# Patch embedding one pair at a time, early loads reordered, image keys drained by two operations, second expert bias on VectorE

## The chip, the cores and the metric

The kernel runs on one core of a Trainium2 chip. Its time is the device time of one execution in microseconds; lower is better. The engines are TensorE (PE; PEld for its weight loads), VectorE (DVE), ScalarE (ACT), GpSimd (POOL) and SyncE (SP), which here only issues DMAs. They run side by side and are ordered by semaphores.

## What is computed

One early-fusion block over 16 images and 16 texts of 128 tokens, width 256, all in float32:

```python
y = einsum(patches(x), W) + b + pos              # 64 tokens per image, 768 values each
h = concat([y, txt], axis=1)                     # 16 x 192 tokens
n = layernorm(h)
w = floor(24 + 96 * sigmoid(signal(n[:, -1], n[:, -2], alpha)))   # one width for all
a = softmax(where(|i - j| <= w // 2, q k^T / 4, -1e30)) v         # 16 heads of 16
h = h + (per-head W_o of a) @ Wfc + bfc
f = layernorm(h)
e = argmax(f @ Wr + br);  g = softmax(f @ Wr + br)[e]             # 8 experts
out = h + g * (gelu(f @ W1[e] + b1[e]) @ W2[e] + b2[e])
```

## The kernel before

**Stages.** Two images with their texts are a pair; there are 8. A pair has three tiles of 128 tokens: T0 and T1 (the two texts) and TI (both images). The attention stage has 6 steps a pair (48), two for each tile, 8 heads a step. The expert stage runs over 31 tiles of 128 tokens that were sorted by expert through a table in DRAM.

**Order of the work.** TensorE's order is written out by hand. A step has three slots, A, B and C, and `FILLS` says which small works ("fills") stand in each: XT (transposes of the normalised rows), K, Q, V (projections), TT, ONT, FC (output), XF, LG (router), RK (ranks), IMG (image rows). Each fill takes the next of four PSUM banks in a ring (banks 4 to 7); the engine that reads it raises the bank's semaphore, and the fourth fill behind it waits for that. ScalarE and VectorE read the fills in the same order. `FIRST` holds the fills ahead of step 0.

**The start.** SyncE issues all loads in one queue (lines 452 to 483): small columns, token weights with the first half of the patches in three parts, the rows of the second bias, the other patches, two texts, 16 blocks of the output weights (line 470, behind GpSimd's zeroing), the remaining weights, and last the distances for the mask (line 477) and the expert selectors. TensorE embeds all patches: 24 matmuls of 512 columns, in two halves of 12, transposed (line 613), the second half mixed with `FIRST`; ScalarE adds bias and position (line 952), and the fill IMG transposes a pair back (line 644), ScalarE copying it to `h` (line 995). VectorE clears V buffers and banks, computes the fluctuation signal from the last two text rows (lines 1101 to 1117), rounds the second bias to three bf16 rows (lines 1126 to 1130), and makes the mask (line 1282), which 16 DMAs set into `mask_rows` (line 522). A matmul record in the trace is half of a float32 matmul: 12 embedding matmuls are 24 records.

**A step.** `scores` sets the mask into PSUM (line 720) and adds the products (lines 728, 737, 740). VectorE takes negated maxima (line 1184), ScalarE the exponentials (line 964), TensorE transposes the probabilities (lines 752, 757), VectorE and ScalarE copy them, and `values` multiplies by V two steps later. The keys are drained by VectorE into even and odd heads: a text by two operations of 256 elements (line 1162), an image by four of 128 (line 1158). GpSimd normalises (lines 1452 to 1457) and adds the output bias to the residual rows (line 1462). Router and ranks run on VectorE between the maxima.

**A tile of the expert stage.** `up` (line 854), the transposes of the tile after next (line 822), and `down`: one bf16 matmul of the expert's selector with the bias rows (line 864), then 8 matmuls (line 871). VectorE multiplies by the gate and adds the residual rows in one operation (line 1397), GpSimd scatters the result.

## Time and profile before

| | us |
|---|---|
| runs | 583.33, 585.12, 587.36 (median 585.12) |
| profiled execution | 583.45 |
| its span, first to last instruction | 581.6 |
| TensorE busy | 542.5 (93%) |
| VectorE, ScalarE, GpSimd busy | 293.7, 272.5, 193.4 |

The span is shorter than the execution's own time by what lies around it. A record's duration of TensorE includes the way through the array, so durations of neighbours overlap; the distance between starts is the rate.

### The profile page before, as it was taken

How to read it: one execution, taken by the hardware profiler on the slowest of the kernel's cores; microseconds unless marked ns; L12 is line 12 of the kernel's file. 1: busy time of each engine (PE TensorE's matmuls, PEld its weight loads, DVE VectorE, ACT ScalarE, POOL GpSimd, SP SyncE). 2: the span in 40 equal slices, each digit the busy share in tenths (PEclk: the TensorE clock that was granted, in tenths of full speed). 3: DMA queues.
4: the chain of work that ended last, by engine and by line, in shares of the span. 5: the costliest groups of instructions: out<-in, count | busy, mean ns of one | idle time of the engine just before them, and what ended most of it. 6: DMA issues, size and time to landing. Idle time of an engine off the chain costs nothing.

```text
span 581.6 us, 16528 instructions
## 1 busy us (share of the span) xinstructions
PE 542.5 (93%) x6184; PEld 451.5 (78%) x6185; DVE 293.7 (50%) x856; ACT 272.5 (47%) x875; POOL 193.4 (33%) x236
## 2 busy tenths in 40 slices
PE   5988999999999999999999899889999999999992
PEld 2455878777687787777876698789999999999981
DVE  7536797786987879878789535101111111111100
ACT  1135767675575666656665554133333333333330
POOL 2504062171551715517115344322222222222211
PEclk9998999999999999999999999999999999999997
...
GB/s 266 197 70 96 14 102 62 107 41 28 101 62 105 37 34 101 59 93 43 25 103 26 335 103 102 149 392 150 178 195 200 195 209 219 192 189 207 81 12 0
DMA packets 28836, 70.93 MB, mean 122 GB/s; under 512 B 10363, under 2 KB 16532, under 8 KB 23654
## 3 DMA queue, kind: packets, MB, share of 16 engines
...
## 4 chain that ended last, share of the span: by engine, by line
PE 68%; DVE 11%; SPq 6%; DMA 5%; ACT 5%; issue 3%; POOL 1%; POOLq 0%
PE bank L854 17%; PE bank L871 15%; PE bank L654 6%; PE bank L752 5%; ACT prob L964 4%; PE bank L728 3%; PE bank L775 3%; PE bank L659 3%; PE bank L674 3%; DMA slot_table<-meta,slot_i 2%; PE bank L720 2%; PE bank L757 2%; SPq L522 2%; DMA w_sb<-in_w 1%; DVE nmax L1184 1%
## 5 line engine op out<-in xcount | busy, mean ns | idle before, releaser
L964 ACT ACTIVATE prob<-bank,nmax 128x192 f32<-128x192 f32 (+1 forms) x384 | 130.6, 431 | 72.6 <-DVE nmax L1184 71.0
L1050 ACT ACTIVATE hidT<-bank,w_sb 128x128 f32<-128x128 f32 x248 | 70.7, 369 | 147.8 <-PE bank L854 147.8
L854 PEld LDWEIGHTS bank<-tokT,w_sb 128*128 128x128 f32 x992 | 115.5, 192 | 6.2 <-issue 2.4
L854 PE MATMUL bank<-tokT,w_sb 128*128 128x128 f32 x992 | 116.8, 275 | 3.7 <-DMA w_sb<-in_w 2.4
L871 PE MATMUL bank<-w_sb,hidT 128*128 x496 | 112.8, 380 | 0.0
L871 PEld LDWEIGHTS bank<-w_sb,hidT 128*128 128x128 f32 x496 | 91.6, 190 | 11.6
L1184 DVE TENSOR_REDUCE nmax<-bank 128x2 f32<-128x384 f32 (+1 forms) x192 | 85.0, 504 | 27.2 <-PE bank L728 20.6
L1514 POOL DMA_INDIRECT out<-y_sb,tmeta x31 | 31.1, 1004 | 141.5 <-DVE y_sb L1397 140.3
L1397 DVE SCALAR_TENSOR_TENSOR y_sb<-bank,tmeta,rows_sb 128x256 f32<-128x256 f32 x31 | 15.0, 483 | 95.8 <-PE bank L871 93.4
L752 PE MATMUL bank<-cst,prob 128*128 128x128 f32 x384 | 57.2, 281 | 2.9 <-ACT probT L971 2.2
L1309 DVE COPY tokT<-bank 128x256 f32<-128x256 f32 x31 | 13.1, 423 | 90.2 <-PE bank L822 90.2
L654 PE MATMUL bank<-xT,wqkv_sb 128*128 128x128 f32 x384 | 52.5, 280 | 4.1 <-DVE kz_odd L1158 1.4
L654 PEld LDWEIGHTS bank<-xT,wqkv_sb 128*128 128x128 f32 x384 | 46.6, 191 | 9.0 <-DVE kz_odd L1158 2.3
L752 PEld LDWEIGHTS bank<-cst,prob 128*128 128x128 f32 x384 | 42.6, 141 | 12.9 <-ACT probT L971 4.3
L1466 POOL TENSOR_SCALAR rstd<-mv 128x1 f32<-128x1 f32 x24 | 5.7, 236 | 134.1 <-DVE mv L1218 134.1
L1191 DVE COPY probT<-bank 128x384 f32<-128x384 f32 x96 | 49.4, 544 | 1.7 <-PE bank L752 1.6
L1482 POOL DMA_INDIRECT rows_sb<-rows_scratch,tmeta x31 | 30.5, 983 | 15.0 <-issue 9.0
L613 PE MATMUL bank<-w_sb 128*128 128x512 f32 x48 | 24.9, 655 | 6.4 <-DMA w_sb<-in_patches 6.4
L1468 POOL TENSOR_SCALAR hx<-hx,mv,rstd 128x256 f32<-128x256 f32 x24 | 29.9, 1244 | 2.5
L1457 POOL TENSOR_SCALAR xhat<-h,mv,rstd 128x256 f32<-128x256 f32 x24 | 29.2, 1228 | 0.9
...
L674 PE MATMUL bank<-wf_sb,onT 128*128 128x256 f32 x96 | 24.7, 380 | 0.0
(192 smaller groups left out, 714.4 us busy)
## 6 DMA issues: line engine op xcount, KB each, us to landing
...
```

The costliest lines, as they stand in the source:

```text
L654: last = mm(ps[:, 128 * m:128 * m + 128], wqkv_sb[:, k, c + 128 * m:c + 128 * m + 128], xT[:, k, 128 * t:128 * t + 128], start=(k == 0), s ...
L674: last = mm(ps[:, 0:D], onT[:, t, k, :], wf_sb[:, k, :], start=(k == 0), stop=(k == 1))
L752: last = nc.tensor.transpose(ps[:, 128 * c:128 * c + 128], prob[:, k % 2, g, 128 * c:128 * c + 128], eye)
L854: last = mm(up_ps[r][n][:, 128 * (f % 4):128 * (f % 4) + 128], w1_sb[:, c, k * FF + 128 * f:k * FF + 128 * f + 128], tokT[:, r, k, :], sta ...
L871: last = mm(dst, hidT[:, r, k, :], w2_sb[:, bass.ds(e, 1), k, :].rearrange("p a n -> p (a n)"), start=False, stop=(k == FT - 1))
L964: last = a_(prob[:, k % 2, g, c], S[g][:, c], ACT.Exp, bias=nmax[:, g, i:i + 1])
L1050: last = a_(hidT[:, r, f, :], up_ps[r][n][:, 128 * (f % 4):128 * (f % 4) + 128], ACT.Gelu, bias=w1_sb[:, c, 2 * FF + f:2 * FF + f + 1])
L1184: v.tensor_reduce(nmax[:, g, :], S[g][:, 0:2 * n].rearrange("p (a n) -> p a n", a=2), AXX, ALU.max, negate=True).then_inc(maxed, 1)
L1191: last = v.tensor_copy(probT[:, g, :], bank_of(key)[:, 0:384])
L1468: q.tensor_scalar(hx[:, t, D:2 * D], hx[:, t, 0:D], mv2[:, t, 0:1], rstd2[:, t:t + 1], ALU.subtract, ALU.mult).then_inc(xf_ready, 1)
L1482: q.indirect_dma_start(rows_sb[:, t, :], None, rows_dram[0:EARLY_BATCHES * SEQ, :] if early else rows_dram, bass.IndirectOffsetOnAxis(ap=t ...
L1514: q.indirect_dma_start(out, bass.IndirectOffsetOnAxis(ap=tmeta[:, u, 0:1], axis=0), y_sb[:, r, :], None, bounds_check=TOK - 1, oob_is_err= ...
```

## The change

- Embedding: IMG of a pair is now 6 matmuls, with the patches as weights and the token weights as 256 moving columns, straight to token rows. Pair 0 stands in `FIRST`, pair 1 in step 0, the others in the last step of a pair, two pairs ahead. VectorE adds the sum of bias and position while it copies (`image_rows`). The transposed buffer is gone.
- Loads: they are issued in another order; ScalarE issues token weights, projection weights and one small column load. The output blocks come as one block-diagonal array, the mask distances in bf16 and already laid out, the second bias as 8 broadcast rows, patches in three pieces. The table's padding is written later.
- Start: 14 bf16 matmuls on ones stand ahead of the embedding. V buffers are set by GpSimd, banks are not cleared, the mask is made in place by two operations, K and Q of T1 move to `FIRST`, V of TI and the product of the output weights (WF) move into steps 0 and 2.
- Keys of TI: the matmuls write image by image, and two operations of 256 elements drain them.
- Second bias: the bf16 matmul is gone; VectorE loads the tile's expert number, and one operation makes gate times bias plus residual before the down result is there; a second adds gate times that result.

```diff
-FIRST = [("IMG", 0, 0), ("XT", 0, T0), ("XT", 0, T1), ("K", 0, T0), ("Q", 0, T0), ("XT", 0, TI), ("K", 0, TI),
-         ("V", 0, T0), ("V", 0, TI), ("IMG", 1, 0)]
+FIRST = [("IMG", 0, 0), ("XT", 0, T0), ("XT", 0, T1), ("K", 0, T0), ("Q", 0, T0), ("K", 0, T1), ("Q", 0, T1),
+         ("XT", 0, TI), ("K", 0, TI), ("V", 0, T0)]
...
+    r = [key for key in r if key not in FIRST]
+    if P == 0:
+        r += {(0, "B"): [("V", 0, TI)], (0, "C"): [("IMG", 1, 0)], (2, "C"): [("WF", 0, 0)]}.get((j, slot), [])
...
-            sp.dma_start(bias_f[0][0:3 * E, :], b_rows).then_inc(biasrow_in, 16)
-            sp.dma_start(patch_sb[:, 1, :, :], patches[1]).then_inc(embed_in[-1], 16)
+            sp.dma_start(last2, txt_last).then_inc(last_in, 16)
+            sp.dma_start(alpha_c, alpha.partition_broadcast(128)).then_inc(last_in, 16)
             for b in range(2):
                 sp.dma_start(h[:, b, :], txt[b]).then_inc(text_in[b], 16)
...
-            for i in range(H):
-                r = 16 * (i % 8)
-                sp.dma_start(diag_sb[r:r + 16, i // 8, r:r + 16], wo_blocks[i]).then_inc(diag_in, 16)
+            sp.dma_start(patch_sb[:, 0, :, :], patches[:, 0, :, :]).then_inc(patch_in[0], 16)
+            sp.dma_start(cst[:, :], const).then_inc(const_in, 16)
+            sp.dma_start(posb_bc[:, :], pos.partition_broadcast(128)).then_inc(pos_in, 16)
+            sp.dma_start(btok_bc, b_tok.partition_broadcast(128)).then_inc(pos_in, 16)
+            sp.dma_start(dist_sb, dist).then_inc(dist_in, 16)
+            sp.dma_start(bv_bc[:, :], b_v.partition_broadcast(128)).then_inc(bv_in, 16)
+            sp.dma_start(patch_sb[:, 1, :, :], patches[:, 1, :, :]).then_inc(patch_in[1], 16)
+            sp.dma_start(bfc_bc[:, :], b_fc.partition_broadcast(128)).then_inc(weights_in, 16)
+            sp.dma_start(diag_sb, wo_diag).then_inc(weights_in, 16)
             sp.dma_start(wfc_raw, w_fc).then_inc(weights_in, 16)
-            sp.dma_start(bv_bc[:, :], b_v.partition_broadcast(128)).then_inc(weights_in, 16)
-            sp.dma_start(bfc_bc[:, :], b_fc.partition_broadcast(128)).then_inc(weights_in, 16)
-            sp.dma_start(wqkv_sb[:, :, :], w_qkv).then_inc(weights_in, 16)
             sp.dma_start(br_bc[:, :], b_r.partition_broadcast(128)).then_inc(weights_in, 16)
             sp.dma_start(wr_sb[:, :, :], w_r).then_inc(weights_in, 16)
-            sp.dma_start(dist_sb, dist).then_inc(weights_in, 16)
-            sp.dma_start(sel_sb[:, :, :], sel).then_inc(experts_in, 16)
-            sp.wait_ge(zeroed, 3)
-            sp.dma_start(table_dram.rearrange("(p n) c -> p (n c)", p=128),
-                         pad_rows.bitcast(I32)).then_inc(pads_out, 16)
-            sp.dma_start(rows_dram[TOK:TOK + 1, :], zero_row).then_inc(pads_out, 16)
             def place_text_v(P, b):
...
-            sp.wait_ge(set_dve, 4)
-            for g in range(4):
-                for c in range(4):
-                    sp.dma_start(mask_rows[32 * g:32 * g + 32, c, :], mask[32 * c:32 * c + 32, :]).then_inc(mask_in, 16)
+            load_text(1)
             place_text_v(0, 0)
             place_image_v(0)
-            load_text(1)
-            sp.wait_ge(mask_in, 256)
-            sp.wait_ge(pads_out, 32)
-            sp.wait_ge(patch_done, 4)
-            sp.wait_ge(set_pe, 2)
-            sp.wait_ge(set_dve, 4)
+            sp.dma_start(patch_sb[:, 2:NP, :, :], patches[:, 2:NP, :, :]).then_inc(patch_in[2], 16)
+            sp.dma_start(b2_bc[:, :, :].rearrange("p e n -> p (e n)"), b2.partition_broadcast(128)).then_inc(b2_in, 16)
+            sp.wait_ge(zeroed, 2)
+            sp.dma_start(table_dram.rearrange("(p n) c -> p (n c)", p=128),
+                         pad_rows.bitcast(I32)).then_inc(pads_out, 16)
+            sp.dma_start(rows_dram[TOK:TOK + 1, :], zero_row).then_inc(pads_out, 16)
             def tile_meta(s, r):
                 row = sp.value_load(tile_row[0:1, bass.ds(s, 1)], min_val=0, max_val=TABLE - 128)
...
+                if e == 1:
+                    sp.wait_ge(pads_out, 32)
+                    await_filled(sp, ("WF", 0, 0))
+                    sp.wait_ge(set_dve, 5)
+                if e >= 4:
+                    await_filled(sp, ("IMG", min(e + 1, NP - 1), 0))
...
-            def embed(g, m, k):
-                return mm(bank[2 * g + m][:, :], wtok_sb[:, k, 128 * m:128 * m + 128], patch_sb[:, g, k, :],
-                          start=(k == 0), stop=(k == KD - 1))
...
-                .then_inc(set_pe, 1)
+            pe.wait_ge(ones_set, 1)
+            wide_ones = ones_b[:, :].rearrange("p (a e) -> p a e", a=1).broadcast_to([128, 4, 128])
+            for i in range(14):
+                mm(bank[0][:, :].rearrange("p (a e) -> p a e", a=4), ones_b[:, :], wide_ones, start=True, stop=True)
...
                 if kind == "IMG":
-                    pe.wait_ge(patch_evac, 2 if P < NP // 2 else 4)
-                    for k in range(2):
-                        last = nc.tensor.transpose(ps[:, 128 * k:128 * k + 128], yT[:, k, 128 * P:128 * P + 128], eye)
+                    pe.wait_ge(patch_in[min(P, 2)], 16)
+                    for k in range(KD):
+                        if k in TOK_PARTS:
+                            pe.wait_ge(tok_in[TOK_PARTS.index(k)], 16)
+                        last = mm(ps[:, 0:D], patch_sb[:, P, k, :], wtok_sb[:, k, :], start=(k == 0),
+                                  stop=(k == KD - 1))
                 if kind == "XT":
                     pe.wait_ge(xhat_ready, 3 * P + t + 1)
...
+                        if (kind, t) == ("K", TI):
+                            dst = ps[:, 0:256].rearrange("p (i m n) -> p m i n", i=2, m=2)[:, m, :, :]
                         for k in range(2):
-                            last = mm(ps[:, 128 * m:128 * m + 128], wqkv_sb[:, k, c + 128 * m:c + 128 * m + 128],
...
+                if kind == "WF":
+                    pe.wait_ge(weights_in, 80)
+                    for t in range(2):
+                        last = mm(ps[:, D * t:D * t + D], diag_sb[:, t, :], wfc_raw[:, t, :], start=True, stop=True)
                 if kind == "TT":
...
                 wait(pe, exped, 4 * k)
-                if k == 0:
-                    pe.wait_ge(mask_in, 256)
+                if k == 4:
...
-            for key in FIRST[8:]:
+            for key in FIRST:
+                if key == ("XT", 0, T0):
+                    pe.wait_ge(set_dve, 1)
+                    mm(bank[1][:, 0:2], ones_f[0:BATCH, :], fluct[0:BATCH, :], start=True, stop=True).then_inc(set_pe, 1)
+                    pe.wait_ge(const_in, 32)
+                if key == ("K", 0, T0):
+                    pe.wait_ge(proj_in, 16)
                 fill(key)
-            pe.wait_ge(diag_in, 16 * H)
-            pe.wait_ge(patch_evac, 1)
-            for t in range(2):
-                last = mm(bank[0][:, D * t:D * t + D], diag_sb[:, t, :], wfc_raw[:, t, :], start=True, stop=True)
-            last.then_inc(set_pe, 1)
-            pe.wait_ge(set_act, 3)
...
                 dst = down_ps[:, 0:D]
-                mm(dst, sel_sb[:, bass.ds(e, 1), :].rearrange("p a n -> p (a n)"), bias_rows[:, :],
-                   start=True, stop=False)
                 for k in range(FT):
...
-            act.wait_ge(small_in, 80)
+            for c, (lo, hi) in enumerate(zip(TOK_PARTS, TOK_PARTS[1:])):
+                act.dma_start(wtok_sb[:, lo:hi, :], w_tok[:, lo:hi, :]).then_inc(tok_in[c], 16)
+            act.dma_start(cols[:, 2:6], b_qk).then_inc(const_in, 16)
+            act.dma_start(wqkv_sb[:, :, :], w_qkv).then_inc(proj_in, 16)
+            act.wait_ge(last_in, 32)
             a_(tmp_c, alpha_c, ACT.Exp, scale=-1.0).then_inc(set_act, 1)
...
-                link(v.memset(vals[p][0:64, :, V_LEFT_ODD, :, :], 0.0))
-            for b in RING:
-                link(v.memset(bank[b][:, :], 0.0))
-            dve.wait_ge(small_in, 80)
-            v.tensor_copy(eye_b[:, :], eye)
-            v.tensor_copy(upper_b[:, :], cst[:, C_UPPER:C_UPPER + 128])
-            v.tensor_copy(tok_f[:, :], cst[:, C_TOK:C_TOK + 3])
...
+            ln1(0, [T0, T1])
...
+            def image_rows(key):
+                P = key[1]
+                await_filled(dve, key)
+                if P == 0:
+                    dve.wait_ge(pos_in, 32)
+                    link(v.tensor_tensor(posb_bc[:, :], posb_bc[:, :], btok_bc, ALU.add))
+                wait(dve, hb_ready, 3 * P)
+                wait(dve, xhat_ready, 3 * P)
+                drained_inc(v.tensor_tensor(h[:, TI, :], bank_of(key)[:, 0:D], posb_bc[:, :], ALU.add), key)
...
                     if t == TI:
-                        for i in range(2):
-                            last = v.scalar_tensor_tensor(
-                                z[:, i, :, lo:lo + 64], ps[:, :, 64 * i:64 * i + 64], par_,
-                                b.rearrange("p (m n) -> p m n", n=1).broadcast_to([128, 2, 64]), ALU.mult, ALU.add)
+                        last = v.scalar_tensor_tensor(
+                            z.rearrange("p b m n -> p (b m) n")[:, :, lo:lo + 64],
+                            bank_of(key)[:, 0:256].rearrange("p (a n) -> p a n", a=4), par_,
+                            b.rearrange("p (a n) -> p a n", n=1).broadcast_to([128, 4, 64]), ALU.mult, ALU.add)
...
+            dist4 = dist_sb.rearrange("p (c n) -> p c n", c=4)
             for key in FIRST:
+                if key == ("XT", 0, T0):
+                    ln1(0, [TI])
+                    dve.wait_ge(set_pe, 1)
+                    link(v.tensor_tensor(tmp_d, bank[1][:, 1:2], one_minus, ALU.mult))
+                    v.scalar_tensor_tensor(signal, bank[1][:, 0:1], sig_a, tmp_d, ALU.mult, ALU.add)\
+                        .then_inc(set_dve, 1)
+                if key == ("K", 0, T1):
+                    dve.wait_ge(dist_in, 16)
+                    dve.wait_ge(set_act, 2)
+                    link(v.tensor_scalar(tmp_d, tmp_c, 1.0, None, ALU.add))
+                    link(v.reciprocal(tmp_c, tmp_d))
+                    link(v.tensor_scalar(width, tmp_c, MAX_W - MIN_W, MIN_W, ALU.mult, ALU.add))
+                    v.tensor_scalar(mask_rows[:, :, 0:384], dist4[:, :, 0:384], width, BIG, ALU.is_gt, ALU.mult)\
+                        .then_inc(set_dve, 1)
+                if key == ("V", 0, T0):
+                    v.tensor_scalar(mask_rows[:, :, 384:640], dist4[:, :, 384:640], width, BIG, ALU.is_gt, ALU.mult)\
+                        .then_inc(set_dve, 1)
+                    dve.wait_ge(bv_in, 16)
+                    dve.wait_ge(vals_set, 1)
                 drain(key)
...
+                gate = tmeta[:, u, 1:2].bitcast(F32)
+                e = dve.value_load(tile_expert[0:1, bass.ds(s, 1)], min_val=0, max_val=E - 1)
+                wait(dve, scattered[r], (s - r) * 8)
+                v.scalar_tensor_tensor(y_sb[:, r, :], b2_bc[:, bass.ds(e, 1), :].rearrange("p a n -> p (a n)"),
+                                       gate, rows_sb[:, q, 0:D], ALU.mult, ALU.add).then_inc(b2_added, 1)
+                dve.wait_ge(b2_added, s + 1)
                 dve.wait_ge(down_done, s + 1)
-                wait(dve, scattered[r], (s - r) * 8)
-                v.scalar_tensor_tensor(y_sb[:, r, :], down_ps[:, 0:D], tmeta[:, u, 1:2].bitcast(F32),
-                                       rows_sb[:, q, 0:D], ALU.mult, ALU.add).then_inc(y_ready, 1)
+                v.scalar_tensor_tensor(y_sb[:, r, :], down_ps[:, 0:D], gate, y_sb[:, r, :], ALU.mult,
+                                       ALU.add).then_inc(y_ready, 1)
             def tile(s, r, q, u, ahead=True):
...
             normalise(0, [TI], 2)
-            pool.wait_ge(weights_in, 112)
+            pool.wait_ge(weights_in, 80)
             for t in range(3):
                 add_bias(0, t)
-            pool.wait_ge(pads_out, 32)
+            pc(q.memset(vals[1][:, :, :, :, :], 1.0))
+            q.memset(vals[1][64:128, :, V_LEFT_EVEN, :, :], 0.0)
+            q.memset(vals[1][0:64, :, V_LEFT_ODD, :, :], 0.0).then_inc(vals_set, 1)
+            pool.wait_ge(vals_set, 2)
+            pc(q.memset(pad_rows, 0.0))
+            q.memset(zero_row, 0.0).then_inc(zeroed, 1)
+            q.tensor_copy(pad_rows.bitcast(I32).rearrange("p (n c) -> p n c", c=2)[:, :, 0],
```

## Rows read from the trace of the kernel before

**Rows 1.** The page, part 1: busy time and share of each engine.

```profile
PE 542.5 (93%) x6184; PEld 451.5 (78%) x6185; DVE 293.7 (50%) x856; ACT 272.5 (47%) x875; POOL 193.4 (33%) x236
```

**Rows 2.** Windows: busy time, granted clock, DMA share, GB/s, in three stretches.

```profile
0.00:20.00 20.00, 13.60 (x27) 5.83 (x29) 14.35 (x44) 1.83 (x3) 2.94 (x12) 1.00 0.75 248
200.00:250.00 50.00, 48.52 (x778) 38.93 (x777) 40.61 (x116) 32.92 (x106) 20.91 (x27) 1.00 0.28 62
420.00:460.00 40.00, 40.00 (x285) 37.87 (x285) 4.54 (x10) 12.88 (x46) 11.93 (x12) 1.00 0.61 203
```

**Rows 3.** Chain of waits, first 70 us: start, us, what.

```profile
19.55 6.78 DMA w_sb<-in_dist
```

**Rows 4.** Timeline of the start: start, us, engine line operation, count.

```profile
6.40 13.15 PE L613 MATMUL bank<-w_sb 128*128 128x512 f32 x24 [6.40 <-DMA w_sb<-in_patches]
...
8.63 7.71 SPq L470 DMA_DIRECT2D w_sb<-in_wo_blocks  x16
...
12.02 0.84 DVE L1106 TENSOR_SCALAR w_sb<-w_sb,cols 16x256 f32<-16x256 f32 x2 [1.23 <-POOL cols L1446]
...
14.71 0.15 DVE L1113 TENSOR_TENSOR cols<-w_sb,cst 16x1 f32<-16x1 f32 x1
...
27.59 10.15 SPq L522 DMA_DIRECT2D mask_rows<-mask  x16
...
39.13 0.17 PEld L720 LDWEIGHTS bank<-mask_rows,eye_b 32*32 32x32 bf16 x16 [1.18 <-ACT wf_sb L1021]
```

**Rows 5.** Windows around the first fall of TensorE's clock, columns as rows 2.

```profile
46.00:48.00 2.00, 0.37 (x4) 0.13 (x2) 2.00 (x5) 1.71 (x6) 1.81 (x3) 1.00 0.40 168
50.00:52.00 2.00, 2.00 (x24) 0.84 (x28) 0.51 (x2) 0.00 (x0) 2.00 (x3) 0.50 0.03 8
```

**Rows 6.** Groups by line, first 40 us: count, busy us, mean ns, idle before.

```profile
L1457 POOL TENSOR_SCALAR xhat<-h,mv,rstd 128x256 f32<-128x256 f32 x3 | 3.7, 1229 | 0.2
...
L1462 POOL TENSOR_TENSOR hb<-h,bfc_bc 128x256 f32<-128x256 f32 x3 | 2.3, 801 | 0.0
...
L1453 POOL TENSOR_TENSOR rstd<-rstd,neg_half 128x2 f32<-128x2 f32 (+1 forms) x2 | 1.3, 650 | 0.2
...
L1142 DVE BATCH_NORM_STATS2 stats<-h 128x6 f32<-128x256 f32 x3 | 1.2, 418 | 2.0 <-ACT h L995 2.0
...
L995 ACT ACTIVATE h<-bank 128x256 f32<-128x256 f32 x2 | 0.8, 382 | 1.9 <-PE bank L644 1.9
...
L1282 DVE TENSOR_SCALAR mask<-w_sb,cols 128x640 bf16<-128x640 f32 x1 | 0.6, 643 | 0.0
```

**Rows 7.** Timeline of TensorE's weight loads 220.5 to 258 us.

```profile
221.06 0.31 PEld L728 LDWEIGHTS bank<-kz_odd,qT 32*128 32x128 f32 x8 [0.17 <-issue]
...
248.90 0.97 PEld L654 LDWEIGHTS bank<-xT,wqkv_sb 128*128 128x128 f32 x8 [0.58 <-DVE kz_even L1158]
...
256.55 0.29 PEld L644 LDWEIGHTS bank<-cst,yT 128*128 128x128 f32 x2
```

**Rows 8.** Timeline of VectorE in the same stretch.

```profile
222.11 1.94 DVE L1184 TENSOR_REDUCE nmax<-bank 128x2 f32<-128x384 f32 x4
...
233.36 1.95 DVE L1184 TENSOR_REDUCE nmax<-bank 128x2 f32<-128x384 f32 x4 [0.21 <-PE bank L728]
...
243.52 0.87 DVE L1162 SCALAR_TENSOR_TENSOR kz_even<-bank,cst,cols 128x256 f32<-128x256 f32 x2
...
247.72 1.13 DVE L1158 SCALAR_TENSOR_TENSOR kz_even<-bank,cst,cols 128x128 f32<-128x128 f32 x4 [0.34 <-PE bank L654]
```

**Rows 9.** Timeline of one expert tile (446 to 458 us).

```profile
448.87 0.48 DVE L1397 SCALAR_TENSOR_TENSOR y_sb<-bank,tmeta,rows_sb 128x256 f32<-128x256 f32 x1 [3.12 <-PE bank L871]
...
452.36 0.27 PE L864 MATMUL bank<-bias_rows,sel_sb 128*128 128x256 bf16 x1
...
452.47 3.62 PE L871 MATMUL bank<-w_sb,hidT 128*128 x16
...
456.22 0.48 DVE L1397 SCALAR_TENSOR_TENSOR y_sb<-bank,tmeta,rows_sb 128x256 f32<-128x256 f32 x1 [3.14 <-PE bank L871]
```

265 lines of the change are left out of this document (104 added, 161 removed).

## The prediction

> **What bounds it now.** I read the page first. TensorE is busy 93% of the span, its weight loads 78%, VectorE 50% [rows 1]. A share over the whole span hides the stages, so I then read the stretches: in the start TensorE works 13.6 of 20 us, in a stretch of the attention stage 48.5 of 50, with VectorE at 40.6, and in the expert stage 40.0 of 40, with VectorE at 4.5 [rows 2]. So an instruction taken from TensorE in the expert stage is worth its whole length, one added in the attention stage costs nearly its whole length, and the start can give time back without any work going away. Third, the chain of waits of the start and its timeline: 16 small DMAs of the output weights take SyncE's queue 7.71 us, the last load that the mask waits for (dist) lands 6.78 us after its issue at 19.55, and the mask is then copied into place by 16 DMAs, 10.15 us of queue from 27.59 on. The first mask matmul, where the 48 attention steps begin, stands at 39.13 [rows 3, 4]. The patch embedding (24 records, 13.15 us from 6.40 on, and as many later) is done for all pairs in that time.
>
> **The start.** Removed: the 16 + 16 DMAs, the rounding of the second bias, the embedding of pairs 1 to 7, two memsets of V buffers and four of banks on VectorE. What decides now, step by step (all times are estimates):
> - Data of pair 0, by the shapes in the diff: token weights 0.79 MB, patches 0.39, text 0.29, plus what shares the engines with them, some 0.4 MB of projections: 1.9 MB. The 20 us stretch moved 248 GB/s in the mean, which would be 7.6 us [rows 2]; issue now begins with them, on two queues, so I take 7.0, the last part of the weights last.
> - Embedding of pair 0: six matmuls of 256 columns, 12 records. Sixteen such records take 3.45 us between the starts of the expert rows (452.47, and the same spacing to the next group), 0.216 each [rows 9]: 2.6 us, ends 9.6.
> - VectorE: the last rows' chain ran 12.02 to 14.86, 2.84 us [rows 4]; from about 6.2 it ends at 9.0. Eight constant copies and three operations of the sigmoid, 1.5: 10.5. Position sum and image rows, two operations of 256 elements at about 0.44 (two took 0.87) [rows 8]: 11.4.
> - Statistics 0.42 and aggregation about 0.2 [rows 6]: 12.0. GpSimd's rstd 0.65 and about 0.25, xhat 1.23 [rows 6]: 14.1. Two transposes and a ScalarE copy of 0.38 [rows 6], 0.8 with handoffs: 14.9. K of the image, 8 records, 0.97 in a like row [rows 7]: 15.9. Its drain 0.9 [rows 8]: 16.8. Four handoffs not counted, 0.7: scores at 17.5.
> - Beside it, the mask. Before, 640 elements took 0.643 us, 1.0 ns each [rows 6]. The first of two operations has 1536 elements, so 1.5 us, from about 13: 14.6; K of text 1 follows, 15.5, under the 16.8. The second (1024, 1.0 us) stands ahead of V and of the first maxima: I charge 0.3.
> The Trainium skill, page "VectorE: DVE Perf Modes", section "What auto-detection actually checks", says that a one-source operation whose tensors are all 16-bit and in SBUF can run several elements per cycle. The old mask read f32, so no row shows this; by the rule both operations would be some 1.8 us shorter together and the 0.3 would vanish.
> So the attention steps begin at 17.5 in place of 39.13: **21.6 us less**. Bounds: if dist (0.66 MB, with 3.5 MB up to it) comes at the mean 248 GB/s it lands at 14.1, and mask, two drains and V follow: about 20, 19 us less. If the handoffs are free and the data come sooner: 16, 23 less. Loads issued by ScalarE have no row; like SyncE's they are taken at half a microsecond each (7.71 for 16) [rows 4], and ScalarE has nothing else to do there, 1.83 us of 20 [rows 2]. The V memsets and table pads on GpSimd stand behind its xhat and bias sums, and only the second pair's xhat comes after them.
>
> **Pair 0's steps.** The combined output weights (4 records of 256 columns, 0.9) move in here; V of the image and the embedding of pair 1 (0.9 + 2.6) take the place of K and Q of text 1 (1.0 + 1.0) in step 0, where TensorE waits for the exponentials: 0.1. With the 0.3 above: **+1.3**.
>
> **The embedding of pairs 2 to 7** moves to the last slot of a pair's last step. It takes the place of two transposes of 0.22 together [rows 7], and 12 records are 2.58: +2.36, six times, +14.2 if TensorE alone counted. But VectorE is late just behind that slot: its chain from the router to 233.36 has its first idle 0.21 there, and it takes the maxima at 222.11, where the scores' weight loads began at 221.06 and a score matmul takes half a microsecond, so they lay there 0.55 us [rows 7, 8]. The longer slot lets VectorE finish the router ahead, at the cost of the image rows (0.42, on ScalarE before, 0.38 [rows 6]), which fit in the slot's own tail. I credit 0.55 each time a router stands there, 5 times: 2.8. Sum **+11.4**, bounds +14.2 (no credit) and +6 (VectorE's chain alone sets the two steps behind the slot, in which it has no idle for 11 us, and only 1 us of each slot is paid).
>
> **Image keys.** TensorE waits for this drain in each pair: the next weight load is 0.58 late behind four operations of 1.13 [rows 7, 8]. Two of 256 elements take 0.87 [rows 8]. 0.26 × 7 pairs: **−1.8**; bounds 0 and −2.
>
> **Second bias.** The bf16 bias matmul begins at 452.36, the next at 452.47: 0.11 us, 31 tiles, **−3.4** [rows 9]. VectorE gets a register load and a 0.48 us operation per tile. It idles 3.1 us ahead of its result in a tile of 7.35 [rows 9], while the down matmuls run, so both hide; without that cover they would cost 31 × 0.5 = 15 us for the operation alone. What a register load costs on VectorE no row shows; up to 2.6 us it is hidden, as the result itself is needed only behind the next tile's up matmuls. Bounds −3.4 and 0.
>
> **Sum.** −21.6 + 1.3 + 11.4 − 1.8 − 3.4 = −14.1. The profiled execution took 583.45 (span 581.6), so 569.3. The median shown, 585.12, is 1.7 above it: **forecast 571**.
>
> **Rivals.**
> A, the start pays less (chance 0.17). TensorE's part of the start is 2.6 + 4 us of keys and queries; if data or VectorE's now longer list ahead of the image rows come 6 us late, and the slot has no credit: −15.6 + 1.3 + 14.2 − 1.8 − 3.4 = −5.3, 580. For it: eight loads are now wanted in the first 10 us. Against: issue was the queue's limit before, not bytes.
> B, slower (0.06): the clock. Between 46 and 48 us TensorE worked 0.37 of 2 us; between 50 and 52 its granted clock is 0.50, that is 1.2 GHz, and the same work takes twice its time [rows 5]. Now the start consists of short groups with waits between. If the low level lasted from the start through pair 0's steps, some 8 + 30 us of TensorE work would double; a third of it hidden in waits, that is +25: 596. It decides from 20 us of work at 1.2 GHz on. Against: the 14 matmuls on ones ahead of the embedding, and that the old start at full grant had waits of its own.
> The Trainium skill, page "TensorE: Matmul & The Clock Gate", section "What's actually happening", says that the slow clock is the default state and that work of the engine lifts it; the fall in these rows agrees, and by that rule the start would run partly slow and end a few us late, as in A.
> C, more comes back (0.12): the attention stage was bound by VectorE around the router, +6 in place of +11.4: 565.
> D, the bias on VectorE is not hidden (0.03): +15 on 571, 586, and shown by TensorE waiting for y_sb.
> The forecast as it stands has 0.62.
>
> **Numbers.** Forecast's own range 566 to 577; with A and C, 563 to 580. About 1% (5.9 us) is what can be told from no change. Below 579.3: the forecast, C and a half of A lie there, 0.62 + 0.12 + 0.09 = 0.83. Within 1%: the rest of A, and D, 0.11. Slower: B, 0.06.
>
> **What would show it.** First mask matmul near 17.5 (16 to 20); the six last steps of a pair 1.8 longer each; the wait for the key drain 0.3 or gone; the tile period 7.24 in place of 7.35; no bf16 bias in it; TensorE's clock at 1.0 from 10 us on but for one dip. A first mask matmul behind 24, a clock of 0.5 over 10 us or more, or a tile period above 7.35 would make the prediction wrong.

## Result, and the profile after

The changed kernel takes 580.07 us (median of 20 runs, 578.08 to 584.04), the kernel before 583.88 on the same chip (20 runs): ratio 0.9942, interval 0.9927 to 0.9957. In two later comparisons, on other chips, the same kernel gave 0.9912 (0.988 to 0.9944) and 0.9931 (0.9905 to 0.9958). The profiled executions differ by 5.4 us, 583.45 against 578.08, where the forecast had 14.1. The one after the change is the fastest of its 20 runs and the one before lies near its median, so the traces show more gain than the medians do (3.8 us). The prediction's own sign of being wrong, a first mask matmul behind 24, came (24.17); a tile period of 7.24 came too. The forecast of 571 (563 to 580) was 9 us too low.

The page of the kernel after, part 1, against [rows 1]:

```profile
PE 540.7 (94%) x6199; PEld 458.3 (80%) x6200; DVE 302.8 (53%) x865; ACT 266.3 (46%) x863; POOL 197.8 (34%) x240
```

Its windows, columns as [rows 2], the start cut into pieces (the columns hold, for TensorE, its weight loads, VectorE, ScalarE and GpSimd in turn, the busy us and the number of records; then the granted clock, the DMA share and GB/s):

```profile
0.00:20.00 20.00, 14.10 (x56) 9.11 (x57) 9.60 (x43) 2.93 (x7) 9.08 (x17) 0.83 0.70 227
0.00:6.40 6.40, 5.36 (x14) 1.84 (x15) 0.48 (x5) 1.43 (x2) 2.32 (x8) 1.00 0.55 154
6.40:10.90 4.50, 0.00 (x0) 0.00 (x0) 2.34 (x10) 0.06 (x1) 1.22 (x3) 0.77 1.00 389
10.90:16.10 5.20, 5.18 (x13) 3.94 (x13) 3.69 (x18) 0.00 (x0) 3.59 (x4) 0.54 0.82 253
200.00:250.00 50.00, 49.08 (x782) 39.84 (x774) 38.38 (x108) 30.67 (x100) 17.58 (x24) 1.00 0.24 57
410.00:450.00 40.00, 40.00 (x280) 37.77 (x279) 7.72 (x17) 13.69 (x48) 11.93 (x12) 1.00 0.61 204
```

The two later stages are as full as before. The start is not: for 4.5 us TensorE does nothing while every DMA engine is busy (share 1.00), and the 5.2 us behind it are worked at a granted clock of 0.54. The chain of waits (start, us, what) says the same, and with the timeline below it answers [rows 3, 4]:

```profile
2.58 8.29 DMA w_sb<-in_patches
...
10.92 5.20 PE bank L615 x12
...
17.36 3.82 PE bank L629 x32
...
22.25 1.13 PE bank L629 x8
23.38 0.86 PE bank L634 x4
```

```profile
16.67 0.42 DVE L1092 TENSOR_TENSOR h<-bank,posb_bc 128x256 f32<-128x256 f32 x1
...
18.85 1.23 POOL L1422 TENSOR_SCALAR xhat<-h,mv,rstd 128x256 f32<-128x256 f32 x1
...
19.88 0.62 DVE L1258 TENSOR_SCALAR mask_rows<-w_sb,cols 128x1536 bf16<-128x1536 bf16 x1
...
24.17 0.14 PEld L701 LDWEIGHTS bank<-mask_rows,eye_b 32*32 32x32 bf16 x16 [0.33 <-issue]
```

The first mask matmul stands at 24.17 in place of 39.13. I then took the starts of all 48 steps, that is of each step's first mask weight load, from both traces, and the differences close the account of the span (581.6 to 576.0, -5.6):

| where | forecast | measured |
|---|---|---|
| start | -21.6 | -15.0 |
| pair 0, without its last slot | +1.3 | -0.4, 0.2 of it keys (the clock hides some 1.4, see below) |
| embedding in the last slot of pairs 0 to 5 | +11.4 | +14.5 (2.37, then 5 x 2.42) |
| image keys, pairs 1 to 6 (7 with pair 0) | -1.8 (7) | -1.5 (6 x 0.25) |
| a stall in pair 2 | none | -1.3 |
| steps 0 and 1 behind the slot | in the 11.4 | -0.3 |
| expert stage | -3.4 | -1.7 |

Two of these terms are the luck of the two profiled executions and not the change: the stall in pair 2, and a fall of the clock in step 2 of pair 0. In the trace before the clock is at 0.50 from 49.18 to 52.59, inside that step, and the eight records of its scores take 1.66 us; in the profile after there is no such fall:

```profile
49.81 1.66 PE L728 MATMUL bank<-kz_even,qT 32*128 32x384 f32 x8
```

```profile
34.97 0.93 PE L709 MATMUL bank<-kz_even,qT 32*128 32x384 f32 x8
```

The step takes 6.85 before, 6.37 after, and 7.82 in a repeat of the changed kernel that has the fall. So a fall costs this step 1.45 us, and without it pair 0 would stand near +1.0 (an estimate), close to the forecast +1.3. Of the 5.4 us between the profiles 1.3 and some 1.4 are these two.

### The profile page after: what moved, and what is told of

Its sections match the earlier page's. It is cut to its first block, busy times and chain, and to the rows that moved or that the text cites. A ratio compares the mean times of both kernels' runs of the same rounds, so it can differ in the third digit from the quotient of the medians.

```text
span 576.0 us, 16672 instructions
## 1 busy us (share of the span) xinstructions
PE 540.7 (94%) x6199; PEld 458.3 (80%) x6200; DVE 302.8 (53%) x865; ACT 266.3 (46%) x863; POOL 197.8 (34%) x240
## 4 chain that ended last, share of the span: by engine, by line
PE 74%; DVE 10%; DMA 5%; ACT 4%; issue 2%; SPq 1%; POOL 1%; DVEq 0%; POOLq 0%
PE bank L821 17%; PE bank L836 16%; PE bank L629 7%; PE bank L733 5%; PE bank L615 4%; PE bank L709 4%; PE bank L634 3%; ACT prob L924 3%; PE bank L756 3%; PE bank L655 3%; DMA slot_table<-meta,slot_i 2%; PE bank L701 2%; PE bank L738 2%; PE bank L645 2%; DMA w_sb<-in_w 2%
## 5 line engine op out<-in xcount | busy, mean ns | idle before, releaser
L1364 DVE SCALAR_TENSOR_TENSOR y_sb<-bank,tmeta,y_sb 128x256 f32<-128x256 f32 x31 | 15.0, 485 | 60.7 <-PE bank L836 60.5
L615 PE MATMUL bank<-w_sb 128*128 128x256 f32 x96 | 24.9, 414 | 4.5 <-DMA w_sb<-in_patches 4.5
L615 PEld LDWEIGHTS bank<-w_sb 128*128 128x128 f32 x96 | 19.4, 208 | 7.7 <-DMA w_sb<-in_patches 5.0
```

The costliest lines, as they stand in the source:

```text
L615: last = mm(ps[:, 0:D], patch_sb[:, P, k, :], wtok_sb[:, k, :], start=(k == 0), stop=(k == KD - 1))
```

## Experiments

Each ran beside the kernel before on its chip; ratios are to that kernel, with 95% intervals. The changed kernel itself stood beside them on two chips only; its ratios were 0.9912 to 0.9942, and a ratio in or near that range shows no difference from it. The runs of one kernel spread over 3.5 to 8 us, so medians tell only the largest edits apart; single terms are read from one trace each. L numbers in rows are lines of the kernel named.

**The start: the clock.** 36 matmuls on ones ahead of the embedding.

```diff
-            for i in range(14):
+            for i in range(36):
```

> The changed kernel with 36 in place of 14 matmuls on ones ahead of the first embedding. Theory 1 (TensorE idled 4.5 us before the patches landed, its clock fell to 1.2 GHz, and the embedding of pair 0 ran there): the embedding takes 2.6 us in place of 5.2 and ends near 13.5. VectorE's list ends at 14.9 and is next, so the first mask matmul comes 1.3 to 2.6 us earlier than at 24.2, and the time falls by as much. Rival (the clock did not matter, VectorE's constants and the loads set the start): first mask matmul unchanged within 0.3 us.

584.75 us, 0.9944 (0.9914 to 0.9974). Timeline of TensorE, and a window:

```profile
11.14 2.75 PE L615 MATMUL bank<-w_sb 128*128 128x256 f32 x12
...
32.00:36.50 4.50, 4.19 (x62) 2.35 (x62) 2.22 (x5) 2.15 (x8) 4.18 (x5) 0.62 0.97 414
```

The embedding takes 2.75 us instead of 5.20 and the mask comes at 22.06, 2.1 earlier. So half the clock is worth 2.1 us of the start: of the 2.45 that the embedding gains 2.1 arrive, and then TensorE waits for the text rows. In this trace the clock also fell at 33.08, and step 2 of pair 0 took 7.83 instead of 6.37, which gives 1.5 back. Seven other changed kernels have that fall too, so it isn't shown that the 36 matmuls brought it. The median shows no gain over the changed kernel.

**The start: the patches.** They go first on SyncE's queue, and the projection weights are issued only when they have landed.

```diff
+            sp.dma_start(patch_sb[:, 0, :, :], ...)      # ahead of txt_last
...
+            act.wait_ge(patch_in[0], 16)
             act.dma_start(wqkv_sb[:, :, :], w_qkv).then_inc(proj_in, 16)   # was ahead of these waits
```

> The changed kernel with the patches of pair 0 issued first on SyncE and the projection weights issued by ScalarE only when these patches have landed. Theory 1 (the patches landed at 10.9 as they shared the engines with 0.8 MB of projection weights): they land near 6.5, the embedding starts near 7, right behind the 14 matmuls on ones and at full clock, and ends near 10; VectorE's list, which waits for texts and constants until about 14.9, is next, so the first mask matmul comes 1.5 to 3 us earlier. Rival A (the order makes no difference, only the sum of bytes does): patches still near 10, no gain. Rival B (the projection weights now come too late): keys wait for them, loss of 1 us or more.

587.04 us, 0.9971 (0.9937 to 1.0005).

```profile
6.84 2.75 PE L615 MATMUL bank<-w_sb 128*128 128x256 f32 x12
...
18.85 6.16 PE L629 MATMUL bank<-xT,wqkv_sb 128*128 128x128 f32 x32 [5.20 <-DMA wqkv_sb<-in_w_qkv]
```

The embedding is done by 9.6, at full clock; the projection weights, issued at 7.01, land at 18.81 behind what had been queued before them. TensorE waits 5.20 us, and this time the 32 records of keys and queries run slowly (6.16 us). Mask at 28.02. Theory 1 has the embedding right, rival B the outcome.

**The start: patches first, weights in their place.** Twelve more matmuls on ones behind the embedding.

```diff
+            sp.dma_start(patch_sb[:, 0, :, :], ...)      # ahead of txt_last; cst behind pos and b_tok
...
+                    for i in range(12):                  # behind the embedding of pair 0
+                        mm(bank[0]..., ones_b[:, :], wide_ones, start=True, stop=True)
```

> The patches of pair 0 go first on SyncE's queue, the constants behind the position and bias rows, the projection weights stay where they are, and twelve matmuls on ones (512 columns) follow the embedding of pair 0, while TensorE waits for the image rows. Theory 1 (the start is late by the landing of the patches, and the embedding is then done at half clock): patches land at 5 to 7, the embedding's records take 2.6 to 2.8 us at the full clock and end by 9.6, the mask at 21.2, 3 us less than the changed kernel. Theory 2 (VectorE's list up to 14.9 and the projection weights set the keys): embedding as early, but the mask not before 23.5, at most 0.7 us less.

585.27 us, 0.9923 (0.9893 to 0.9953). The chain of waits:

```profile
2.79 7.51 DMA h<-in_txt
...
12.85 2.76 POOL xhat L1424 x2
...
16.34 4.76 PE bank L629 x32
```

The embedding ends at 8.77 instead of 16.11, and the mask stands at 24.10: 7.3 us earlier there bring 0.07. Now the text is late, GpSimd's two xhat follow it, and keys and queries take 4.76 instead of 3.82, because the clock is down from 15.27 to 18.69. Theory 2 has the mask right; whether its reason, VectorE's list, is right too, the next run tells.

**The start: image rows early.** As above, with position and bias rows on ScalarE's queue, the image rows ahead of VectorE's constants, and the signal's matmul behind Q of text 0.

```diff
             ln1(0, [T0, T1])
+            image_rows(FIRST[0])
+            ln1(0, [TI])
```

> The patches first on SyncE's queue and twelve matmuls on ones behind the embedding, as in the run before, and besides: position and bias rows on ScalarE's queue behind the token weights; the image rows and their statistics ahead of the constants and of the chain on the last rows in VectorE's list; the matmul for the signal moved behind Q of text 0. Theory 1 (VectorE's list, in which the image rows stood behind 16 operations and the constants, sets the start once the embedding is early): image rows at 10 to 13 in place of 16.6, GpSimd's xhat of the image done by 17.5 in place of 20.2, mask at 21.5 (20.5 to 22.5) in place of 24.2, the keys and queries of the text now the limit. Theory 2 (loads and GpSimd's two xhat of the text set it, the image's own place is no matter): mask at 23.5 or later. Ratio to before 0.987 to 0.992 by theory 1, within the noise of one chip the same as the changed kernel by theory 2.

586.81 us, 0.9959 (0.993 to 0.9987).

```profile
2.82 7.97 DMA h<-in_txt
...
13.26 2.71 POOL xhat L1429 x2
...
16.70 3.41 PE bank L627 x16
```

The image rows are there at 12.27, 4.4 us earlier, and the mask at 25.84, 1.7 later. Theory 2 holds: the image rows' place in VectorE's list was not the limit. The text's chain is: its statistics start at 10.89, its second xhat ends at 15.96, and the half clock, from 14.24 to 21.06, now lies on its keys and queries.

**The start: text first.** Last rows and text lead SyncE's queue, alpha goes behind the constants, position and bias rows stand behind the projection weights on ScalarE's queue. VectorE takes the image rows right behind its constants, and the signal's matmul stays behind Q of text 0.

```diff
             sp.dma_start(last2, txt_last).then_inc(last_in, 16)
-            sp.dma_start(alpha_c, ...)
             for b in range(2):
                 sp.dma_start(h[:, b, :], txt[b]).then_inc(text_in[b], 16)
             sp.dma_start(patch_sb[:, 0, :, :], ...)
             sp.dma_start(cst[:, :], const)
-            sp.dma_start(posb_bc[:, :], ...)             # and btok_bc; both now on ScalarE's queue
+            sp.dma_start(alpha_c, ...)
...
+            image_rows(FIRST[0])                         # VectorE, behind the constants
+            ln1(0, [TI])
```

> The start in the order of its longest chain: the last rows and the text go first on SyncE's queue, then patches, constants and alpha; position and bias rows go behind the projection weights on ScalarE's queue; VectorE takes the image rows and their statistics behind the constants, and the signal's matmul stands behind Q of text 0. Theory 1 (text, GpSimd's xhat, transposes and the 32 records of keys and queries are the longest chain of the start, and bytes arrive at some 400 GB/s whatever their order): text lands at 5 to 6, first xhat at 7.5, first transpose at 9 to 10.5, keys and queries done by 15.5, mask at 18 to 19.5, 5 to 6 us less than the changed kernel; ratio to before 0.983. Theory 2 (the last of the three large loads, the projection weights, decides, not the order of the rows): keys start no earlier than 12.5, mask at 21.5 to 22.5, and a clock of 0.5 in the way. Theory 3 (it only reorders the waits): 24.

578.51 us, 0.9903 (0.9873 to 0.9932); the mask at 21.84. In the second run alpha goes ahead of the patches, the position and bias rows ahead of the projection weights on ScalarE's queue, and 20 matmuls on ones stand in front:

> The text-first start, with alpha ahead of the patches, position and bias rows ahead of the projection weights on ScalarE's queue, and 20 matmuls on ones in place of 14, until the patches land. Theory 1 (from the image rows to the first mask matmul it is 7.3 to 7.6 us in every start, and the image rows wait for the end of the embedding, at half clock, and for the bias rows landing at 14): embedding at the full clock, 9.2 to 12; image rows at 12.5 in place of 14.6, mask at 19.5 to 20.5 in place of 21.85. Theory 2 (the projection weights, now landing at 12 to 14, take over): keys and queries not before 14.5, mask at 21.5 to 23. Ratio to before by theory 1: 0.987 to 0.99, by theory 2 no better than 0.990.

584.0 us, 0.9925 (0.9896 to 0.9954); control on that chip 583.38. Chains of the first and of the second:

```profile
2.10 7.05 DMA w_sb<-in_patches
...
9.20 4.54 PE bank L613 x12
```

```profile
2.58 8.97 DMA w_sb<-in_patches
...
11.59 4.31 PE bank L613 x12
```

With text first the xhat begins at 8.68 instead of 11.97, but the embedding, first in TensorE's list and at half clock, holds its transposes until 13.75: 2.3 us won of the 5 to 6 expected. Theory 2 of the first run has the number (21.84) but not the place: the projection weights landed at 9.51, and the embedding was what held. In the second run two 128 KB broadcasts and alpha stand ahead of the patches, which are issued 0.5 us later and land 2.4 us later (11.54, before 9.16), and the mask is back at 24.21. That lies outside what both theories said; the embedding again ran slowly (4.31) and ended at 15.90.

**The slot: half the work.** Pairs 2 to 7 use three of the six patch matmuls (the embedding is incomplete).

```diff
+                        if P >= 2 and k % 2:
+                            continue
```

> The changed kernel, where the embedding of pairs 2 to 7 leaves out every second of its six matmuls (half of the patch values are not used). Theory 1 (each record in that slot costs TensorE its whole 0.216 us, nothing is absorbed): the last step of pairs 0 to 5 falls from 8.79 to 7.5, 7.7 us in all. Rival (part of the slot is paid back by VectorE's lead in the next two steps, as forecast): 3 to 5 us in all, the steps 0 and 1 of the next pair growing.

577.09 us, 0.9796 (0.9751 to 0.984), the lowest ratio of all runs. The slot's work falls from `2.84 ... x12` below to:

```profile
245.37 1.54 PE L617 MATMUL bank<-w_sb 128*128 128x256 f32 x6
```

The last step goes from 8.79 to 7.49 in five pairs (7.45 to 6.15 in pair 0), 7.8 us in all, and steps 0 and 1 stay at 5.95 and 5.35. The slot costs what TensorE does in it; VectorE absorbs nothing. Theory 1 holds.

**The slot: another place.** The embedding of the next pair in the second slot of step 0.

```diff
-    (0, "B"): [("K", T1, 0)], ...  (5, "C"): [("LG", 0, -1), ("IMG", 0, 2)],
+    (0, "B"): [("K", T1, 0), ("IMG", 0, 1)], ...  (5, "C"): [("LG", 0, -1)],
```

> The changed kernel, with the embedding of a pair moved from the last slot of the last step, two pairs ahead, to slot B of step 0, one pair ahead, between the keys of T1 and the second half of the probability transposes. Theory 1 (TensorE's waits of 0.3 to 0.5 us in steps 0 and 1 are for copies by ScalarE and VectorE that follow the scores by a fixed delay, so work set between them covers them): 0.5 to 0.8 us less for each of six pairs, 3 to 5 us in all. Rival (the waits only move, as VectorE is full in these steps and now has the image rows there too): no gain, or up to 2 us more.

582.22 us (6 runs), 0.9878 (0.9836 to 0.9921). Step 0 goes from 5.95 to 8.19 and the last from 8.79 to 6.15: 38.42 a pair in place of 38.80 in pairs 3 to 5. Pair 0 gains more, 2.2, and pair 6, which now holds an embedding, loses 2.3 (36.16 to 38.42), so the trace gives some 1.8 us in all (an estimate, falls of the clock and stalls set aside), under the 3 to 5 of theory 1. What the median shows beyond that didn't come back when the slot was added to the text-first start:

> The same start, and the embedding of the next pair in the second slot of step 0 as in the run with that edit alone. By theory 1 of the start, and 0.4 less a pair for the slot: mask at 18 to 19.5, pairs 2 to 5 at 38.42 in place of 38.80, some 7 us below the changed kernel, ratio to before 0.98. If the slot's earlier ratio (0.988) was the chip's noise: the same as the run above within 1 us.

579.97 us, 0.9916 (0.9894 to 0.9939), against 578.51 without the slot. 38.43 a pair again, no gain in the medians.

**Image keys with four drains again**, and their matmuls in the order of before.

```diff
-                        last = v.scalar_tensor_tensor(z.rearrange(...)[:, :, lo:lo + 64], ...)
+                        for i in range(2):
+                            last = v.scalar_tensor_tensor(z[:, i, :, lo:lo + 64], ...)
```

> The image's keys again drained by four operations instead of two, in all pairs. Theory 1 (TensorE waits for this drain once in a pair): step 4 of pairs 1 to 6 back from 6.58 to 6.83, 1.8 us in all, the wait ahead of the next weight load back to 0.58. Theory 2 (the longer last slot or VectorE's other work has taken the wait over): step 4 stays at 6.58 to 6.65, under 0.5 us in all.

585.44 us, 0.9923 (0.9898 to 0.9949). Step 4 is back at 6.83 from 6.58 in every undisturbed pair: 7 x 0.25. Timelines of VectorE and of the weight loads:

```profile
286.22 1.13 DVE L1102 SCALAR_TENSOR_TENSOR kz_odd<-bank,cst,bk_par 128x128 f32<-128x128 f32 x4 [0.34 <-PE bank L627]
...
287.40 0.97 PEld L627 LDWEIGHTS bank<-xT,wqkv_sb 128*128 128x128 f32 x8 [0.58 <-DVE kz_odd L1102]
```

**The second bias: left out, and moved.** First without register load and bias operation (the result lacks the bias), then both for tile 1 ahead of the placing of the last pair's tokens.

```diff
-                e = dve.value_load(tile_expert[...])
-                v.scalar_tensor_tensor(y_sb[:, r, :], b2_bc[:, bass.ds(e, 1), :]..., gate, rows_sb..., ...)
```

> The second bias is left out altogether (no register load, no first operation on VectorE, 31 tiles): the result lacks it. Theory 1 (both are hidden but in tile 1, where VectorE stands in front of TensorE): the wait of 0.85 us ahead of the down matmuls of tile 1 goes, the later tiles keep a period of 7.25, median 1 us lower (0.5 to 1.7). Theory 2 (what VectorE does for the bias also slows the tiles behind): the period falls below 7.24, or more than 2 us in all.

582.83 us, 0.9904 (0.9874 to 0.9935). TensorE's timeline:

```profile
358.28 3.72 PE L836 MATMUL bank<-w_sb,hidT 128*128 x16 [0.77 <-DVE y_sb L1359]
...
375.94 3.81 PE L821 MATMUL bank<-tokT,w_sb 128*128 128x128 f32 x32 [0.93 <-DMA w_sb<-in_w]
382.60 3.83 PE L821 MATMUL bank<-tokT,w_sb 128*128 128x128 f32 x32 [2.63 <-DMA w_sb<-in_w]
```

```diff
             take_ranks(("RK", NP - 1, 0))
+            bias_ahead(1, 1, 1, 1)
             place_tokens(NP - 1)
```

> The register load and the bias operation of tile 1 stand ahead of the placing of the last pair's tokens on VectorE, where it waits for the slot table. Theory 1 (those two are what made tile 1 wait): TensorE's wait ahead of the down matmuls of tile 1 falls from 0.85 to 0.1 or less, tile 1 to tile 2 0.7 to 1.0 us earlier, median 0.7 to 1 lower. Theory 2 (the wait is for the slot table or the gather, which come when they come): nothing at tile 1 or given back by tile 2.

583.48 us, 0.9915 (0.9882 to 0.9948). VectorE's timeline:

```profile
359.65 0.17 DVE L1206 TENSOR_SCALAR tok_f<-tok_f 128x3 f32<-128x3 f32 x1 [5.12 <-DMA slot_table<-meta,slot_i]
...
360.94 0.48 DVE L1370 SCALAR_TENSOR_TENSOR y_sb<-bank,tmeta,y_sb 128x256 f32<-128x256 f32 x1
```

The wait of tile 1 stays (0.77 without the bias, 0.96 with it moved): it is for result 1, and that operation stands behind VectorE's wait for the slot table. Without the bias results 1 and 2 lie 4.74 us apart instead of 5.50, and the next two 7.54 instead of 6.61, as before the change (4.64 and 7.57): what tile 1 loses, tile 2 gives back. Theory 1 of both runs fell, but for the steady period that it foresaw. The period of the later tiles, results 6 to 30, is 7.119 in both, so there the bias is hidden in full.

**The clock in pair 0, and all together.** The changed kernel on another chip:

> The changed kernel once more, beside the three that follow on the same chip. Both theories (the start saves 15 us of the 21.6 forecast, and the embedding slot gives its whole cost back): ratio to the kernel before 0.994 (0.992 to 0.996); first mask weight load at 24 to 24.5 us. A rival, that the small gain was this first chip's luck of the clock, would give a ratio of 0.985 or below, or 1.00.

583.46 us, 0.9912 (0.988 to 0.9944). Its trace has two falls that the first did not have, one at 378.99 (below, with the second bias) and this one:

```profile
34.30:37.60 3.30, 3.30 (x44) 1.89 (x37) 1.95 (x4) 1.43 (x5) 2.99 (x4) 0.50 0.96 381
```

Ahead of it TensorE waits 2.25 us for GpSimd's xhat of pair 1. Eight matmuls on ones in that wait:

```diff
+                if (kind, P, t) == ("XT", 1, T0):
+                    for i in range(8): mm(ps..., ones_b[:, :], wide_ones, start=True, stop=True)
```

> Eight more matmuls on ones (512 columns, results unused) just ahead of the transposes of pair 1, where TensorE waits some 2.3 us for GpSimd's xhat. Theory 1 (this wait is one cause of the low clock in the steps of pair 0): no granted clock of 0.5 between 31 and 40 us, the executions' mean clocks at the upper end (.987 or more) each time, and a median 1 us below the changed kernel's. Theory 2 (the low episodes come whatever TensorE does there): the same spread of mean clocks, and no difference, or 0.5 us more for the matmuls.

584.18 us, 0.9914 (0.9874 to 0.9954), no fall there, and no gain. The matmuls themselves make step 1 longer, 6.48 in place of 5.67, so of the 1.45 us that a fall costs 0.6 is left, and where there would have been no fall they lose 0.8. Of the 15 traces of changed kernels without these matmuls 8 show a fall that begins between 32 and 37 us and lengthens step 2 of pair 0 by 1.4 to 1.5; of the two with them neither does. That speaks for theory 1 as to the place, but two traces can miss it by chance, and its 1 us is not seen in the medians.

> All together: patches first with the twelve matmuls, the embedding of the next pair in the second slot of step 0, the bias operation of tile 1 ahead of the placing of the last pair's tokens, eight matmuls ahead of the transposes of pair 1. If the parts add as estimated: -3 (start), -2.3 (slot), -1 (tile 1), -1 (clock), 573 on the first chip, ratio 0.98 to the kernel before. If the start is set by VectorE's list: -4.5, ratio 0.986. If they don't add: 0.99 or more.

584.25 us, 0.9925 (0.9887 to 0.9963). The parts don't add: the start stayed at 24.16, and TensorE stalled where it has nothing to wait for in pair 2:

```profile
126.43 0.27 PE L763 MATMUL bank<-probT,v_even 128*17 128x64 f32 x1 [2.61 <-issue]
```

The control of the last comparison:

> The changed kernel on the same chip, as the control. Ratio to before 0.992 to 0.995, mask at 23 to 24.5; the run above is then 3.5 to 4.5 us faster by theory 1 and 1 to 2.5 by theory 2.

583.38 us, 0.9931, mask at 24.25. The run beside it was not faster. No version with a whole result beats the changed kernel by more than the chips' spread; text first has the best claim, 0.9903 with a mask 2.3 us earlier.

## Why the prediction was wrong

**The start, data of pair 0: the first step that failed.** I had them at 7.0 and the patches landed at 10.87. The mean rate was not the fault: 154 GB/s for 6.4 us and 389 for the next 4.5 make 252 in the mean up to 10.87, and I took 248. The amount was: 2.7 MB had moved by then, where I counted 1.9. And I took 7.0 where my own division gave 7.6. Loads issued in the first 5 us (projection weights, constants, position and bias rows, mask distances) share the engines with the patches, and the first load of all lands only at 3.42. Issued first of all, the same patches landed at 5.3, and something else was late: patches at 5.33 went with text statistics at 10.39 in place of 9.51 and constants at 14.07 in place of 11.59, and patches at 5.25 with projection weights, held back for them, at 18.81 in place of 10.39.

**Embedding at half clock: the second.** 2.6 forecast, 5.20 measured, answering [rows 5]; the clock was down from 8.87, 2.5 us after the matmuls on ones had ended, to 15.69. 36 of them restore 2.75. The Trainium skill, page "TensorE: Matmul & The Clock Gate", section "What's actually happening", has the slow clock as the default and work as what lifts it. The traces agree: 5.20 us at 0.54 of the clock against 2.75 us at the full one for the same records. I had the row, and put its price into a rival instead of into the sum. Along the path that I summed these two terms are 3.9 + 2.6 = 6.5 of the 6.6 missing.

**The path of the text rows, put at nothing: the third.** That the two terms add up so well is not the whole cause: where both were mended, with the embedding done at 8.77, ahead of my 9.6, the mask still stood at 24.10. I followed the image alone. Beside it the text rows go through statistics (from 9.51), GpSimd's two xhat, their transposes and the 32 records of keys and queries, and I priced them only in rival A. With 36 matmuls on ones the embedding ended at 13.89, and TensorE waited for the second xhat of the text; first the profile after, then that run:

```profile
11.97 2.71 POOL L1422 TENSOR_SCALAR xhat<-h,mv,rstd 128x256 f32<-128x256 f32 x2
```

```profile
14.86 0.44 PE L620 MATMUL bank<-cst,xhat 128*128 128x128 f32 x2 [0.29 <-POOL xhat L1422]
```

From there the mask came at 22.06, and that is what this path alone allows with the text landing at 9.5: 4.6 us behind my 17.5, whatever the embedding does. VectorE's list ahead of the image rows ended at 14.86 too, where I had 10.5, because the chain of the last rows stood behind the text's statistics at 9.51.

**The rest of the start came out right in sum, by other steps, which is luck.** From the end of the embedding to the mask I had 7.9, measured 8.06. I went through the image rows, statistics and xhat; the chain went through the transposes and the 32 records of text (3.82), and both are of nearly one length. That is why moving the image chain alone won nothing. The mask operation took 0.62 us on 1536 elements, not the 1.5 of the price per element from [rows 6]. The Trainium skill, page "VectorE: DVE Perf Modes", section "What auto-detection actually checks", has one-source operations on 16-bit tensors in SBUF run faster than one element per cycle. This trace agrees: 0.62 us for 1536 elements, where 640 read from f32 took 0.64. It was not on the path, as forecast. Its cost isn't fixed: 1.20 us in the image-first run, beside GpSimd's memset.

**The slots: the credit failed.** +11.4 forecast, +14.5 measured, my upper bound +14.2. Timelines of TensorE and VectorE around one slot:

```profile
250.53 2.84 PE L615 MATMUL bank<-w_sb 128*128 128x256 f32 x12
...
254.05 0.93 PE L709 MATMUL bank<-kz_even,qT 32*128 32x384 f32 x8
...
254.99 1.49 DVE L1133 TENSOR_REDUCE nmax<-bank 128x2 f32<-128x384 f32 x3 [0.43 <-PE bank L709]
```

VectorE now waits for the scores, 0.43 us, and still starts 0.94 behind their loads, against 1.05 in [rows 7, 8]. So the scores need 0.94 to be there: VectorE waits for the group of eight records, 0.93 long, and I had taken the length of one, half a microsecond. It was 0.11 late, not 0.55. One assumed duration carried 2.8 us.

**Image keys: right.** The drain falls from 1.13 to 0.88 and the wait behind it from 0.58 to 0.33 [rows 7, 8]:

```profile
280.65 0.88 DVE L1103 SCALAR_TENSOR_TENSOR kz_odd<-bank,cst,bk_par 128x256 f32<-128x256 f32 x2 [0.34 <-PE bank L629]
...
281.57 0.97 PEld L629 LDWEIGHTS bank<-xT,wqkv_sb 128*128 128x128 f32 x8 [0.33 <-DVE kz_odd L1103]
```

**Second bias: right in the loop, half lost ahead of it.** The spacing of the down matmuls is 7.25, and the operation has 2 us of room [rows 9]:

```profile
441.19 3.62 PE L836 MATMUL bank<-w_sb,hidT 128*128 x16
442.46 0.48 DVE L1360 SCALAR_TENSOR_TENSOR y_sb<-b_bc,tmeta,rows_sb 128x256 f32<-128x256 f32 x1 [0.53 <-issue]
444.92 0.48 DVE L1364 SCALAR_TENSOR_TENSOR y_sb<-bank,tmeta,y_sb 128x256 f32<-128x256 f32 x1 [1.97 <-PE bank L836]
...
448.44 3.62 PE L836 MATMUL bank<-w_sb,hidT 128*128 x16
```

From result 6 to result 30 that is 24 x 0.103 = 2.5 us less. The first tiles are set by something else: the table of tiles comes late, and SyncE can load the expert weights only then.

```profile
353.01 0.17 DVE L1206 TENSOR_SCALAR tok_f<-tok_f 128x3 f32<-128x3 f32 x1 [4.55 <-DMA slot_table<-meta,slot_i]
...
367.22 0.34 SPq L513 DMA_DIRECT2D w_sb<-in_w  x1
...
374.60 3.81 PE L821 MATMUL bank<-tokT,w_sb 128*128 128x128 f32 x32 [2.44 <-DMA w_sb<-in_w]
```

From the slot table to that load it is 13.3 us before and 14.0 to 15.4 in the traces of the changed kernels, with the bias or without. What adds this 1 us is open: GpSimd's scatters end at the same distance (5.1 to 5.3), and SyncE waits for their landing.

Here too the profiled execution was a lucky one. From the last step's first mask load to the end it took 258.1 us, against 259.8 before, but 261.6 and 261.1 in the two repeats of the same kernel. Both have a fall of the clock at 379.0 and 377.6, on the group of 32 records behind the wait for the weights, which takes 5.44 in place of 3.81:

```profile
378.58 5.44 PE L821 MATMUL bank<-tokT,w_sb 128*128 128x128 f32 x32 [2.97 <-DMA w_sb<-in_w]
```

Of the 17 traces of changed kernels 13 have a fall that begins between 353 and 388; the one trace before has none. In those repeats the first tiles give back more than the 2.5 us of the loop.

**Rivals.** A came true, with nearly its terms: -15.6 for the start and +14.2 for the slots were in it, and its 580 is the median. That its sum of -5.3 meets the -5.4 between the profiles is in part luck: the stall in pair 2 and the fall of the clock in pair 0, 2.7 us together, were not in it, and the bias and the slots came out worse than it had them. Its chance, 0.17, was too low, because I set the data of eight loads against a mean rate instead of listing what had to be moved by when. B's mechanism, the clock, came as part of A and not as its 20 us. C and D did not come.

## What to carry to other kernels

Before a start is priced, add up every byte that is under way when the load that matters lands, and not the bytes of the wanted loads alone, at the mean rate of a start (252 GB/s here; at the 389 of its full stretch 2.7 MB would again give 7.0). Then price the first matmuls behind the wait at half clock, and write down every path to the first step, not the one that looks longest. Where two chains of a start differ by less than 1 us, moving one ahead wins nothing and moves the loads of the other back. A credit for an engine said to be late needs a row that shows when its data is there; at a step where it waits for them, that row is in the trace.

## What the runs showed beside this

A load's time goes by what else is under way: alpha, 0.5 KB, landed 5.1 us after its issue although it was second in SyncE's queue, and the projection weights took 8.3 us issued at 2.13 and 11.8 issued at 7.01. First place did help the patches, 5.3 in place of 10.9 in every run that gave it to them.

Every trace of a changed kernel but one has the clock at 0.5 for 3.4 to 10.2 us within the first 25 us. The one without it has 36 matmuls on ones. Twelve of them behind the embedding went with a fall at 15.27 in place of 8.87, now on the text's keys and queries.

The falls part the runs. Of the 20 runs of the changed kernel the 9 with a mean granted clock of 0.987 to 0.989 took 578.08 to 579.52 us, and the 11 with 0.981 to 0.984 took 579.95 to 584.04. In the two later comparisons the median of this mean clock was 0.990 for the kernel before and 0.984 and 0.983 for the changed one. A difference of 0.006 over 582 us is 3.5 us of the full clock (an estimate, and an upper bound of the loss, as some of it lies in waits): part of what the change gains goes back as clock.

TensorE, ScalarE and VectorE stand still at one place in steps 3 and 4 of pair 2, in which no engine waits for anything shown. The steps together are 0 to 5.2 us longer than in the other pairs: 1.3 before the change, 0 in the profile after it, 1.7 and 0.5 in the two repeats of the same kernel. Its cause was not tried.
